# Moving the row-mask work behind the first two products, with 28 leading transposes instead of 40

**Profiler page.** How to read it: one execution, slowest core, us unless ns; L and a number is a source line. 1 busy time by engine, 2 the same in 40 slices (tenths; PEclk the granted TensorE clock), 3 DMA queues, 4 the chain that set the end, 5 groups by cost and what they waited for, 6 DMA issues and landing times.

```text
span 195.3 us, 4005 instructions; the slowest of 8 cores (194.4 to 195.3 us)
## 1 busy us (share of the span) xinstructions
PE 185.2 (95%) x1330; PEld 149.7 (77%) x1330; DVE 163.6 (84%) x535; ACT 132.7 (68%) x291; POOL 84.0 (43%) x97
## 2 busy tenths in 40 slices
PE   7999999999999999999999999999999999999830
PEld 7876779767677778687968787676879999989820
DVE  0539999999999998789999999998673889896893
ACT  3589999778968999494789648998623150672522
POOL 1235966263226227433463424699500300566323
PEclk9999999999999999999999999999999999999995
DMA  4998992000000000000003000000000000000033
GB/s 147 251 328 242 142 316 85 3 0 0 3 2 0 3 0 0 2 7 0 0 3 107 0 2 3 0 0 3 0 0 3 2 0 3 0 2 0 3 107 107
DMA packets 8422, 9.17 MB, mean 47 GB/s; under 512 B 1361, under 2 KB 7122, under 8 KB 8402
## 3 DMA queue, kind: packets, MB, share of 16 engines
q1 hardware_dynamic: 8402, 8.92, 16.2%
HBM read 7.87 MB, written 1.05 MB: 46 GB/s over the span
## 4 chain that ended last, share of the span: by engine, by line
PE 93%; DVE 5%; POOL 1%; issue 1%; POOLq 0%
PE turned_bank L838 15%; PE out_bank L861 14%; PE job_bank L828 13%; PE job_bank L620 12%; PE job_bank L622 11%; PE job_bank L621 11%; PE turned_bank L628 4%; PE job_bank L688 1%; PE job_bank L690 1%; PE job_bank L689 1%; PE job_bank L743 1%; DVE adjacent L1289 1%; PE turned_bank L861 1%; DVE stats L1292 1%; DVE adjacent L1283 1%; PE turned_bank L620 1%
## 5 line engine op out<-in xcount | busy, mean ns | idle before, releaser
L1353 POOL TENSOR_TENSOR probs<-probs,row_inv 128x512 f32<-128x512 f32 x32 | 34.1, 1067 | 42.2 <-DVE row_inv L1142 42.2
L1049 ACT ACTIVATE probs<-probs,exp_bias 128x512 f32<-128x512 f32 x64 | 45.7, 715 | 3.0 <-DVE exp_bias L1133 3.0
L1133 DVE CUSTOM_DVE_ANT_0 probs<-job_bank,column_bias,row_neg_scale 128x512 f32<-128x512 f32 x64 | 46.5, 746 | 0.4 <-issue 0.4
L1151 DVE TENSOR_TENSOR turned<-turned_bank,edge_sent 128x512 f32<-128x512 f32 x64 | 41.9, 680 | 3.1 <-PE turned_bank L838 2.8
L838 PE MATMUL turned_bank<-ident,probs 128*128 128x128 f32 x256 | 34.5, 276 | 0.0
L838 PEld LDWEIGHTS turned_bank<-ident,probs 128*128 128x128 f32 x256 | 28.8, 141 | 7.0 <-issue 5.2
L1057 ACT ACTIVATE probs<-probs,row_inv 128x512 f32<-128x512 f32 x32 | 23.0, 718 | 8.9 <-DVE row_inv L1142 8.8
L861 PE MATMUL out_bank<-turned,value 128*64 128x256 f32 x192 | 22.9, 384 | 0.0
L1334 POOL TENSOR_TENSOR rstd<-var,neg_half 128x1 f32<-128x1 f32 (+1 forms) x12 | 7.9, 656 | 29.2 <-DVE var L1162 29.2
L861 PEld LDWEIGHTS out_bank<-turned,value 128*64 128x64 f32 x192 | 12.9, 136 | 7.7 <-issue 2.3
L530 POOL TENSOR_TENSOR edge<-edge,adjacent 128x512 f32<-128x512 f32 x8 | 10.7, 1346 | 17.1 <-ACT edge L1009 17.1
(11 more groups left out here) (208 smaller groups left out, 471.5 us busy)
## 6 DMA issues: line engine op xcount, KB each, us to landing
adjacent<-in_adj_t_dram SPq DMA_DIRECT2D x4, 512.0 KB, 9.5
x_turned<-in_x_t_dram SPq DMA_DIRECT2D x4, 256.0 KB, 6.5
adjacent<-in_W_qk_dram SPq DMA_DIRECT2D x4, 256.0 KB, 5.7
mix<-in_x_dram SPq DMA_DIRECT2D x2, 512.0 KB, 7.6
edge<-in_W_v_dram SPq DMA_DIRECT2D x1, 512.0 KB, 9.3
hop<-in_L_gnn_W_out_dram SPq DMA_DIRECT2D x1, 512.0 KB, 10.7
out_dram<-y SPq DMA_DIRECT2D x1, 512.0 KB, 3.0
out_dram<-adjacent SPq DMA_DIRECT2D x4, 128.0 KB, 1.7
```

The costliest lines, as they stand in the source:

```text
L1049: nc.scalar.activation(half, half, ACT.Exp, bias=exp_bias[:, u % STATS:u % STATS + 1], scale=-1.0, accum_out=row_sum[:, i:i + 1]).then_inc ...
L1133: nc.vector.tensor_tensor_reduce(out=unit_probs(s, u), in0=bank[plan.bank["score", u]][:, :], in1=column_bias[:, :], scale=row_neg_scale[: ...
L1151: nc.vector.tensor_tensor(turned[:, u % 2, :, i * P:(i + 1) * P], turned_bank[u % 2][:, :].rearrange("p (j i) -> p j i", j=NT), receivers( ...
L1353: nc.gpsimd.tensor_tensor(half, half, row_inv[:, i:i + 1].broadcast_to([P, N]), ALU.mult).then_inc(probs_written[u % NT].sem, 1)
```

**Timings so far.**

| | before |
|---|---|
| time, median of 3 runs | 197.58 us (197.49 to 198.01) |
| the profiled execution's own time | 196.99 us |
| its span, slowest core | 195.3 us |
| spans of the eight cores | 194.4 to 195.3 us |
| PE busy | 185.2 us (95%) |
| DVE busy | 163.6 us (84%) |
| ACT busy | 132.7 us (68%) |
| POOL busy | 84.0 us (43%) |

**Reference program.**

```python
def _L0_gnn_ref(x, mask, adjacency_mat, distance_mat, W_qkv, W_out, b_out):
    qkv = (x @ W_qkv).reshape(B, N, HEADS, 3, DIM_HEAD)
    q, k, v = (jnp.transpose(qkv[..., i, :], (0, 2, 1, 3)) for i in range(3))
    dots = jnp.einsum('bhid,bhjd->bhij', q, k) * scale
    big = jnp.finfo(dots.dtype).max
    m2 = mask[:, None, :, None] & mask[:, None, None, :]
    dots = jnp.where(m2, dots, -big)
    attn = jax.nn.softmax(dots, axis=-1) * LA
    adj = jnp.where(m2, adjacency_mat[:, None], 0.0)
    dist = jnp.where(m2, distance_mat[:, None], big)
    attn = attn + LG * adj + LD * jnp.exp(-dist)
    out = jnp.einsum('bhij,bhjd->bhid', attn, v)
    out = jnp.transpose(out, (0, 2, 1, 3)).reshape(B, N, HEADS * DIM_HEAD)
    return out @ W_out + b_out

# _L1_gnn_ref: Xw = X @ Wv + bv; alpha = A * exp(leaky_relu(si + sj)), normalised by row;
#              H = sum_k (transition^k X) @ Wk[k] + bk[k]; returns relu(H)
x = _layernorm(x + _L0_gnn_ref(x, nodemask, adj, adj, ...), axis=-1)
x = _layernorm(x + _L1_gnn_ref(x, adj, ...), axis=-1)
```

**Patch.** Two lists of places and one count are changed. In BEFORE, TensorE makes the query product, then the key product, then the mask rows; before it made the mask rows first. VectorE and ScalarE do their share of the mask rows behind the high and low parts of query and key instead of ahead of them. On ScalarE the cast of the mask row stood behind the two conversions of x and ahead of the weights 0 and 1; it now stands behind the weights 1, so the order is x 0, x 1, weights 0, weights 1, cast, query, key, the two copies of the mask rows. The leading transposes are 28 instead of 40.

```diff
 BEFORE_JOBS = [
-    (14.392, "mask_rows", 0, 5.078), (17.614, "query", 0, 7.147), (26.24, "key", 0, 2.102)]
+    (14.4, "query", 0, 7.147), (22.24, "key", 0, 2.102), (28.4, "mask_rows", 0, 2.1)]
 
 BEFORE_SIDE = [
-    (0.278, "x_split", 0), (9.382, "x_split", 1), (11.393, "mask_cast", 0), (16.556, "weights", 0),
-    (18.433, "weights", 1)]
+    (0.278, "x_split", 0), (3.393, "x_split", 1), (8.382, "weights", 0), (15.5, "weights", 1), (17.0, "mask_cast", 0)]
...
-EARLY = 40
+EARLY = 28
```

**Estimate beforehand.** The prediction took the start of the stretch where TensorE, ScalarE and VectorE are all packed (about 15.65 us) as what counts: 0.8 us later, perhaps 0.2 absorbed, so +0.6 us, giving 198.2 us, range 197.3 to 199.1.

**Effect.** The edit cost 0.94% of the run time.

The changed kernel takes 199.29 us (199.22 to 200.31), the kernel before beside it 197.63 us: a ratio of 1.0094 (1.0079 to 1.0109), slower by 1.7 us.

The account below looks back on a forecast made before the run.

Parts of the forecast that it names:

- The direction and the path: Ahead of the first row maximum: TensorE's gain goes into a longer wait for key 1's low part; packed stretch 0.8 us late.
- The length of the chain from the first product to the weights 2: On ScalarE: first product at 7.0 us, mask copies from about 12.4 to 13.4, next two weight conversions from about 13.35.
- The gain at the front: In TensorE's first products: first product at 7.0 us instead of 8.95, key product done at 10.1, up to 1.9 us sooner.
- The parts of that gain: Before the first product: about 1.3 us of transposes goes, mask matmuls leave, the 1.06 us cast no longer precedes first weights.
- Some of it, perhaps 0.2 us, is taken up by small waits later: After the packed stretch begins: small waits absorb perhaps 0.2 us of its 0.8 us delay, leaving +0.6 us.
- The second weights as a gate: On ScalarE: second weights still land at 8.00 us; cast (to about 9.55), high query and key parts and mask copies follow.
- The clock, called a smaller risk,: TensorE, idle for about 1.8 us before 16.4 us, loses its granted clock for a while; then over 199 us.
- The strongest way to the other side: At the start: 1.9 us saved outweighs the copies, packed stretch 0.5 us earlier, 197.0 us; faster by over 0.3%: chance 0.14.

**Why the prediction was wrong.**

The main cause of the outcome is the place of the mask work. In the changed kernel ScalarE waits 1.49 us for the column bias, which VectorE makes behind the low part of key 0, and then copies the mask rows for 0.97 us, all of it between the key product and the conversions of the weights 2 and 3. These 2.46 us account for nearly all of the growth from 3.60 to 6.17 us in the distance from the first product to those conversions. The saving at the front is 1.04 us on average (the first product starts at 7.43 instead of 8.47 us). So the stretch in which TensorE, VectorE and ScalarE are all packed, which begins with the product of query 1, starts 1.6 us later, at 16.78 instead of 15.17 in the mean of the cores (2.5 less 1.04, and 0.14 for one core whose second weights landed late), and the kernel is 1.7 us slower. In a second pair of profiles, on another chip, the front came 1.39 us sooner and the stretch 1.2 us later.

With the whole change but 40 transposes the kernel took 199.25 us (ratio 1.0082, 1.0056 to 1.0108), as slow as with all of it. With the mask rows alone moved behind the two products, query 1 started 9.2 us behind the first product instead of 6.7, and the kernel took 199.52 us (ratio 1.003, 1.0001 to 1.0059, on a chip where the kernel before took 199.05 us, as told below). With ScalarE's two copies moved out of the changed kernel's gap, to behind the high part of key 1, the ratio fell from 1.0094 to 1.0038.

- **The direction and the path.** The forecast was that what TensorE gains in the first products is spent in a longer wait for key 1's low part. It was: on the core that the forecast was read from, the wait of the weight load for that part went from 0.36 to 1.97 us. Slower was forecast, and slower it is.
- **The length of the chain from the first product to the weights 2** was forecast as 7.0 to 13.35 us, 6.35 us. It is 6.17. This term held.
- **The gain at the front was sized too large, and this is the step that failed.** The forecast took the first product at 7.0 us and set it against 8.95, a gain of 1.9 us, from the slowest core of the kernel before. The mean over the eight cores is 1.04 us, and 1.39 in the second pair of profiles. That core had the longest run of transposes (6.89 us, the others 6.0 to 6.6), and so the most to gain. Once the transposes are out of the way the landing of the weights decides, and it differs from core to core: the first product starts at 6.94 to 8.22 us. On the very core the forecast was read from, the sum was nearly right: query 1 started 0.57 us later, 0.8 was forecast. The other seven lost 1.2 to 2.7 us. From the core with the latest first product before to the one with the latest after, the gain was only 0.73 us (8.95 to 8.22), and the second of them ended at 197.0 us against 195.3, which is 1.7 us later. The slowest core of one kernel need not be the slowest of the other; the term should have been taken from all eight.
- **The parts of that gain.** The forecast took 1.3 us of transposes away; on the core that it read, 28 took 4.59 us instead of 6.89, which is 2.30 less. It also counted the cast of 1.06 us that no longer stands ahead of the first weights. Neither was worth its length, since ScalarE waited for those weights to land and converted them at 6.33 us instead of 6.41.
- **"Some of it, perhaps 0.2 us, is taken up by small waits later" was wrong.** From the start of query 1 to the end it is 179.6 to 179.8 us in both kernels on every core at full clock. Not a tenth of the delay is absorbed.
- **The second weights as a gate.** The forecast had them land at 8.00 us. On the slowest core of the profiled execution their conversion began at 9.33, and the cast, the query and key parts and the copies stand behind it in order: 7.28 us from the first product to the weights 2 instead of 6.17. In the old order the same conversion at 8.51 us on one core delayed nothing, since the query part came only at 10.17.
- **The clock, called a smaller risk,** is real but not the main cause. In the profiled execution one core ran at 0.50, the lower level of 1.2 GHz, at 19 to 21 us, behind a wait of 1.78 us, and ended at 198.6 us where the typical core ended at 196.4. The Trainium skill, "TensorE: Matmul & The Clock Gate", Part 1, says that the gate is half-rate by default and that activity releases it; the trace agrees, with 1.00 ahead of the idle time and 0.50 behind it. But the wait alone doesn't decide it: in another execution of the changed kernel a core waited 1.77 us at the same place and stayed at 1.00. In executions of the changed kernel on another chip without a lagging core, it was still 1.0 to 1.2 us slower (198.53 to 198.69 against 197.54). Filling TensorE's wait for key 1 with 1.70 us of idle products left the time at 199.00 us. Single cores lagged with 40 transposes and the moved mask rows too (198.6 and 199.6 us). So the late packed stretch costs 1.0 to 1.2 us without any lagging core, and what brings the lagging core that adds the rest in some executions stays open.
- **The strongest way to the other side** asked for an earlier column bias or shorter waits for weights. Neither came: the wait for the bias is 1.49 us where it was 1.29, and the one for the first weights 1.32 where it was none on the core read.

The cast behind the second weights was not tried by itself. With the mask rows alone moved and the early cast kept, the distance from the first product to query 1 was the same 9.2 us, so on most cores it can't be what costs.

**What to carry to other kernels.**

Small work that runs in an engine's idle time ahead of the first product costs little there (TensorE's mask products held the first product from 8.24 to 8.95 us), and costs its whole length and its wait once it is put between the product and the next link of the chain: 2.46 us here, against a front that came 1.04 us sooner. Before you bank a gain at the start of a kernel, ask what the next thing to arrive is, on every core and not on the slowest alone. Filler products ahead of a load that lands at uneven times may do two jobs: they hide the unevenness, and they keep TensorE from waiting long enough to lose its clock. The second is suggested and not shown: in the four profiles with 40 leading transposes none of 32 cores read 0.50 between 8 and 34 us, in the seven with 28 three of 56 did. The price was 0.5 us on the typical core with the changed order.

**What the runs showed of the hardware.**

- Landing times at the start are uneven. With ScalarE waiting for them, the conversion of the same first weights began at 6.19 to 7.53 us over the eight cores of one execution of the changed kernel, and at 9.45 us on a core of the kernel before with 28 transposes.
- Late data at the start can cost TensorE its clock as well as the wait: in the kernel before with 28 transposes alone one core's TensorE waited 2.01 us, until 8.61, and read a granted clock of 0.50, its level of 1.2 GHz, from 9 until 15.6 us, and a pair of 128x512 products took 1.22 us instead of 0.74. In the changed kernel seven cores of one profile stayed at 1.00 through waits of 1.53 us for key 1, one fell to 0.50 behind 1.78 us, and one of another profile kept 1.00 behind 1.77 us.
- There is a third reading, 0.81, with hardly any idle time ahead of it. On one chip six of eight cores of the kernel before with 28 transposes showed it soon after the packed stretch began, from about 16 us until 25 to 32 us, at a price of 1.3 us on the core read for it; on two other chips the kernel before mostly kept 0.985 and more. With the changed kernel's mask copies moved late only two cores showed it, for some 3 us. The Trainium skill, "TensorE: Matmul & The Clock Gate", Part 1, tells of a peak-current limiter at 13/16 of the clock (81.2%) that takes the whole die once three of its cores run dense matmuls. The value agrees; the extent doesn't here, since with the copies late cores 2 and 3 read 0.81 and 0.82 from 22 to 25 us while cores 0 and 1 read 1.00, and the measurement decides. What the kernel before loses on a chip moves every ratio beside it: the mask rows alone moved measured 1.003 beside a kernel before with low mean clocks, while the changed kernel measured 1.0099 beside one near 0.987. No profile of the kernel before was taken on the chip where it took 199.05 us, so that it had this very stretch there is argued from its mean clocks of 0.970 to 0.983 on most cores, and not shown.
